# Last slab: two layer-1 chunks ahead of the last transposes, and two stores on ScalarE's queue

**Trace summary.** One profiled execution on the slowest core, in us unless ns is written; L12 is line 12 of the kernel. 1 busy time (PEld: TensorE's weight loads), 2 busy tenths in 40 slices (PEclk: granted clock), 3 DMA queues, 4 the chain that ended last, 5 costly groups with the idle time before them and its releaser, 6 DMA issues.

```text
span 393.2 us, 8750 instructions
## 1 busy us (share of the span) xinstructions
PE 356.1 (91%) x3088; PEld 350.4 (89%) x3088; DVE 193.0 (49%) x518; ACT 162.2 (41%) x300; POOL 273.5 (70%) x279
## 2 busy tenths in 40 slices
PE   0564889999999999999999999999999999994997
PEld 0563879999999999999999989999999989994986
DVE  0497524774347542764167433774067533751053
ACT  2352574245523744345523633354523533242412
POOL 4777777777777777777777777777777777774000
PEclk9988798999999999999999999999999999998799
DMA  8999341543253423532253424431252124324030
GB/s 187 247 251 279 73 107 46 126 114 87 64 127 97 100 65 85 140 93 53 65 127 97 95 67 99 125 99 48 67 132 77 47 67 109 103 53 78 0 75 1
DMA packets 46977, 39.04 MB, mean 99 GB/s; under 512 B 33462, under 2 KB 39854, under 8 KB 46962
## 3 DMA queue, kind: packets, MB, share of 16 engines
q1 hardware_dynamic: 37642, 18.95, 19.8%
q0 software_dynamic: 8704, 17.84, 17.5%
q10 hardware_dynamic: 616, 2.05, 1.9%
HBM read 33.06 MB, written 5.76 MB: 99 GB/s over the span
## 4 chain that ended last, share of the span: by engine, by line
PE 59%; POOL 19%; issue 7%; SPq 7%; DMA 6%; ACT 1%; POOLq 0%; DVE 0%
PE lookup L670 24%; POOL rows L391 19%; PE gram L705 18%; PE lookup L686 5%; SPq L288 5%; DMA hot_ids<-ids 3%; PE mlp L729 3%; PE mlp L730 3%; PE mlp L731 3%; PE mlp L800 1%; DMA pair_products<-stage 1%; DMA inter<-pair_products 1%; DMA rows<-tbl,idx 1%; SPq L314 1%; ACT emb L279 0%
## 5 line engine op out<-in xcount | busy, mean ns | idle before, releaser
L391 POOL DMA_INDIRECT rows<-tbl,idx x272 | 272.7, 1003 | 85.9 <-issue 82.0
L670 PE MATMUL lookup<-hot,table_high 125*128 125x256 f32 x576 | 146.0, 293 | 17.5 <-DVE table_low L551 13.3
L546 DVE TENSOR_SCALAR hot<-hot_rows 128x512 fp32r<-128x512 f16 (+1 forms) x320 | 109.3, 409 | 104.4 <-PE lookup L670 95.3
L670 PE MATMUL lookup<-hot,table_low 125*128 125x256 f32 x576 | 142.7, 287 | 0.0
L670 PEld LDWEIGHTS lookup<-hot,table_high 125*128 125x128 f32 x576 | 112.8, 196 | 19.0 <-issue 13.3
L670 PEld LDWEIGHTS lookup<-hot,table_low 125*128 125x128 f32 x576 | 112.9, 196 | 0.0
L705 PE MATMUL gram<-emb 128*108 128x104 f32 x1024 | 103.9, 264 | 1.5 <-DVE emb L279 0.9
L705 PEld LDWEIGHTS gram<-emb 128*108 128x108 f32 x1024 | 102.8, 181 | 2.1 <-issue 2.1
L455 ACT COPY stage<-gram 108x416 f32<-108x416 f32 x128 | 64.7, 505 | 39.1 <-PE gram L705 39.1
L276 ACT COPY emb<-lookup 128x512 f32<-128x512 f32 (+1 forms) x40 | 21.8, 544 | 102.7 <-PE lookup L670 102.7
L686 PE MATMUL lookup<-ident,rows 128*128 128x128 f32 x272 | 39.2, 279 | 14.5 <-ACT emb L279 8.9
(11 more groups left out here) (73 smaller groups left out, 267.1 us busy)
## 6 DMA issues: line engine op xcount, KB each, us to landing
pair_products<-stage SPq DMA_DIRECT2D x28, 175.5 KB
rows<-tbl,idx POOLq DMA_INDIRECT x272, 2.6
raw<-tbl SPq DMA_DIRECT2D x5, 448.0 KB
hot_ids<-ids SPq DMA_DIRECT2D x8, 256.0 KB, 3.3
inter<-pair_products SPq DMA_DIRECT2D x16, 117.0 KB
raw<-tbl ACTq DMA_DIRECT2D x4, 448.0 KB
hot_ids<-ids SPq DMA_DIRECT2D x8, 192.0 KB
hot_ids<-ids SPq DMA_DIRECT2D x8, 128.0 KB, 3.4
```

Source lines behind the costliest of these rows:

```text
L391: nc.gpsimd.indirect_dma_start(rows[h][:, n * EMBED:(n + 1) * EMBED], None, tables[f], bass.IndirectOffsetOnAxis(idx[:, tile, f:f + 1], ax ...
L546: nc.vector.tensor_scalar(hot[:, k, 0:n, :], hot_rows[:, first:first + n, :], float(k), None, ALU.is_equal).then_inc(hot_made, 1)
L670: last = nc.tensor.matmul(lookup[fill % LOOKUP_BANKS][:, n * SLAB:(n + 1) * SLAB], part[t][:, k * EMBED:(k + 1) * EMBED], hot[0:ROW_PARTS, ...
```

**Timings so far.**

| | us |
|---|---|
| measured, median of 3 (lowest, highest) | 396.53 (395.9, 397.41) |
| profiled execution: its time, its span | 395.19, 393.2 |
| busy: TensorE, GpSimd, VectorE, ScalarE | 356.1, 273.5, 193.0, 162.2 |
| last slab, first tile's self-products on TensorE begin | 349.01 |
| TensorE: bank 3's first transpose; second tile's self-products begin | 360.97; 362.94 |
| ScalarE: last copy of self-products begins, lasts | 371.59, 0.51 |
| TensorE: layer 3 of slab 6 (8 matmuls) begins; dense part of the last layer 1 begins | 379.33; 380.22 |
| TensorE: pair part of the last layer 1 begins, after 0.18 idle | 382.08 |
| TensorE: last matmul of the last layer 2 in the chain begins | 388.94 |

**Task.**

```python
e = jnp.stack([tbl_0[ids[:, 0]], ..., tbl_25[ids[:, 25]]], axis=1)        # 2048 x 26 x 128
combined = jnp.concatenate([dense_features[:, None, :], e], axis=1)       # 2048 x 27 x 128
interactions = jnp.einsum('bfd,bgd->bfg', combined, combined)
iu, ju = jnp.triu_indices(27, k=1)
z = jnp.concatenate([dense_features, interactions[:, iu, ju]], axis=1)
h = jnp.concatenate([z, dense_features], axis=1)                          # 2048 x 607
h = jnp.maximum(h @ W_top1 + b_top1, 0.0)                                 # 512
h = jnp.maximum(h @ W_top2 + b_top2, 0.0)                                 # 256
y = h @ W_top3
```

**Modification.** In the last slab, layer-1 chunks 1 and 2 of slab 6 go between bank 2 and bank 3 of the second tile's transposes, on TensorE and, with their evacuations and splits, on ScalarE and VectorE. The four stores of the second tile are divided: SyncE's queue issues two, ScalarE's queue the other two, after ScalarE's last copy and ahead of its evacuation of chunk 3. `store_products` moves out of the SyncE block and takes the queue and the samples. The last three pieces of the diff are ScalarE's, VectorE's and TensorE's steps.

```diff
+        def store_products(queue, tiles, samples):
+            first, n = tiles[0], len(tiles)
+            for j in samples:
...
+                queue.dma_start(dst.rearrange("(f g) q -> f g q", f=FEATURES),
+                                src.rearrange("f g h q -> f g (h q)")).then_inc(products_stored, 16)
...
                 if is_last(slab):
                     sp.wait_ge(gram_emptied, total(slab, GRAM_FILLS, GRAM_TILE_FILLS))
-                    store_products([0])
+                    store_products(sp, [0], range(GROUP))
                     sp.wait_ge(gram_emptied, total(slab, GRAM_FILLS, GRAM_FILLS))
-                    store_products([1])
+                    store_products(sp, [1], range(GROUP // 2))
...
                 if is_last(slab):
-                    empty_tile(slab, 1, *range(TILE_FILLS))
+                    empty_tile(slab, 1, *range(TILE_FILLS - 2))
+                    mlp_of_previous(1, 2)
+                    empty_tile(slab, 1, *range(TILE_FILLS - 2, TILE_FILLS))
                     gram_evacuate(slab, 1)
-                    mlp_of_previous(*range(1, MLP_FILLS))
+                    act.wait_ge(gram_emptied, SLABS * GRAM_FILLS)
+                    store_products(act, [1], range(GROUP // 2, GROUP))
+                    mlp_of_previous(*range(3, MLP_FILLS))
...
                 if is_last(slab):
-                    empty_tile(slab, 1, *range(TILE_FILLS))
-                    for m in range(1, H1C):
-                        split_h1_of_previous(m)
+                    empty_tile(slab, 1, *range(TILE_FILLS - 2))
+                    split_h1_of_previous(1)
+                    split_h1_of_previous(2)
+                    empty_tile(slab, 1, *range(TILE_FILLS - 2, TILE_FILLS))
+                    split_h1_of_previous(3)
...
                 if is_last(slab):
-                    transposes(slab, 1, *range(TILE_FILLS))
+                    transposes(slab, 1, *range(TILE_FILLS - 2))
+                    of_previous(layer1, 1, 2)
+                    transposes(slab, 1, *range(TILE_FILLS - 2, TILE_FILLS))
                     self_products(slab, 1)
-                    of_previous(layer1, 1, 2, 3)
+                    of_previous(layer1, 3)
                     of_previous(layer2, 0, 1)
```

More of the change, by code:

```diff
@@ L288, in load_table @@
                 queue.dma_start(raw[t][part, :], src[part, :]).then_inc(raw_loaded[t], 16)
+        def store_products(queue, tiles, samples):
+            first, n = tiles[0], len(tiles)
+            for j in samples:
+                dst = scratch[:, j * GROUPS + first * QUARTER:j * GROUPS + (first + n) * QUARTER]
+                src = stage_v[j:BLOCK:GROUP, j:BLOCK_COLS:GROUP, first:first + n, :]
+                queue.dma_start(dst.rearrange("(f g) q -> f g q", f=FEATURES),
+                                src.rearrange("f g h q -> f g (h q)")).then_inc(products_stored, 16)
         @block.sync
@@ L306, in load_hot_ids @@
                              ).then_inc(hot_ids_loaded[part], 16)
[L308 to L315, removed]
             def bounce(slab):
@@ L321, in bounce @@
                     sp.wait_ge(gram_emptied, total(slab, GRAM_FILLS, GRAM_TILE_FILLS))
-                    store_products([0])
+                    store_products(sp, [0], range(GROUP))
                     sp.wait_ge(gram_emptied, total(slab, GRAM_FILLS, GRAM_FILLS))
-                    store_products([1])
+                    store_products(sp, [1], range(GROUP // 2))
                 else:
                     sp.wait_ge(gram_emptied, total(slab, GRAM_FILLS, GRAM_FILLS))
-                    store_products([0, 1])
+                    store_products(sp, [0, 1], range(GROUP))
                 stored = 2 * STORES if is_last(slab) else STORES
```

**Estimate beforehand.** Bound near the end by the last slab's chain of gathers, transposes, self-products, stores, loads, layer 1. Sum: 396.5 - 0.2 - 2.5 - 1.2 + 1.8 = 394.4 us, 8 in 10 within 392.3 to 396.6.

**Effect.** Change in run time: -0.37%.

| | us | ratio to before, 95% interval |
|---|---|---|
| before, median of 22 runs (lowest, highest) | 396.89 (394.88, 399.53) | |
| changed, median of 22 runs (lowest, highest) | 395.59 (392.83, 398.75) | 0.9963 [0.9945, 0.9982] |
| changed, profiled execution: its time, its span | 398.29, 396.5 | |

The change makes the kernel faster by 0.37%, about 1.5 us; forecast were 394.4 us and 2.1 us. The profiled execution is among the slowest of the 22, so its trace shows how the change can go badly, not what it brings on average.

The account below looks back on a forecast made before the run.

Parts of the forecast that it names:

- The self-products win 2.5 us if the clock holds, at odds of 60%: Last slab's second tile: self-products fall from 8.7 to 6.2 us if the clock stays at 2.4 GHz, saving 2.5 us; about 60%.
- Two queues win 1.2 us of the stores: Second tile's four stores: the last starts up to 1.7 us sooner, transfers overlap more, so 1.2 us is saved.
- An idle time of about 2 us at the end, and 1.8 us lost there: Before the last layer 1: TensorE idles roughly 2 us in place of 0.2, the clock falls, costing 1.8 us.
- The store term: Stores of the last slab's second tile: dividing them between two queues saves 1.2 us.
- The two clock terms: Last slab: 2.5 us saved in the second tile's self-products, 1.8 us lost by a slower clock at the end.
- The earlier start of the self-products: Last slab's second tile: self-products start only about 0.2 us sooner, since the gathers don't come earlier.
- The case of both clocks falling: Clock falls in both gaps: self-products gain nothing, the end loses up to 2.4 us, giving 397.2 us; strongest opposite case.

**Why the prediction had the direction right and two of its terms wrong.**

The main cause of the outcome: ahead of the second tile's self-products TensorE stands idle for 4.4 us, its clock falls to 1.2 GHz, and 64 self-products take 8.6 us in place of 6.3. Filling the gap with 3.9 us of matmuls of no use, in the kernel before and with nothing else changed, gave 394.0 us, 0.9925 of before [0.9898, 0.9951]: holding this clock alone is worth as much as was hoped of the whole change. The change fills 2.9 us and leaves 1.6 idle; the clock still fell there in both of its traces, though, to judge by the mean clock of whole executions, not in all executions. It also opens a new idle time of 2 us at the end. So it wins in a part of its executions: of the first 22, the 10 with the highest mean clock took 393.9 us in the median, the other 12 took 396.6, close to the 396.9 of before. Together that is 0.9963 [0.9945, 0.9982] and, measured again, 0.9943 [0.9912, 0.9974].

- **The self-products win 2.5 us if the clock holds, at odds of 60%.** The size was nearly right: with the first gap of the changed kernel filled up they took 6.31 us at a mean granted clock of 1.00, 8.63 before, so 2.3 us. The odds are not settled. In both traces of the changed kernel the clock fell (9.1 us at 0.68, 8.8 at 0.71); by the mean clock of whole executions 15 to 25 of 34 can be ones in which it held. The Trainium skill, TensorE: Matmul & The Clock Gate, section "Part 1: The HAM clock gate (the "warmup" mystery)", says that the monitor that sets the clock runs freely and isn't reset when a kernel starts, so that one kernel can fare differently from run to run. The two traces agree at the end of the kernel: 1.9 us of idle time each, the clock at a mean of 0.80 after one and at 1.00 after the other.
- **Two queues win 1.2 us of the stores.** This step failed. The last store started 1.6 us sooner and took 1.4 us longer; from release to the last landing it was 5.94 us in place of 6.11, and 6.10 with the four stores put back on one queue. The DMA engines moved the same 2,844 small packets at the same rate of about 100 GB/s either way. The time was taken from the issue of the stores, which was hidden behind their transfer. The Trainium skill, DMA: Bandwidth & Descriptors, section "Issuing engines are not separate DMA queues", says that transfers end up on the same 16 engines whichever engine starts them; this case's 5.94 against 6.11 us agrees.
- **The second queue has no other effect.** This wasn't said, but the sum assumed it. Putting the four stores of the changed kernel back on SyncE's queue gave 397.45 us, ratio 1.0002 [0.9973, 1.0032], so that the change's gain was no longer seen, though the intervals touch. ScalarE, not held for the 1.85 us of issuing, evacuated chunk 3 at 0.9 us after its last copy in place of 2.0; TensorE ended its work behind the stores sooner and idled 2.95 us before the pair part of the last layer 1, and in that trace the last layers took 10.0 us at a mean clock of 0.68.
- **An idle time of about 2 us at the end, and 1.8 us lost there.** The idle time came out at 1.98 us, but by luck. The stores were to take 1.2 us off the wait and took 0.17, which by the forecast's own reckoning makes it 2.9 us, and it was 2.95 with the stores on one queue; issuing from ScalarE, which wasn't reckoned with, delayed TensorE's work behind the stores by about 1 us and so took the rest away. The loss was 8.6 - 7.0 = 1.6 us in the trace in which the clock fell; in the second trace it was nothing (7.04 us from the first pair matmul to the last of layer 2, before 6.99). Filling the end alone brought no measurable time over the change (0.9957 [0.9927, 0.9987]); what the end costs on average is open.
- **The sum.** A gain of 2.1 us was forecast, 1.5 measured; of the 1.2 us between 394.4 and 395.59 us, 0.4 lies in the time of before, 396.53 in the forecast and 396.89 in the 22 runs. The store term was 1.0 us too large. The two clock terms, of opposite sign, stand in the sum in full, while as far as traces and mean clocks tell each applies to a part of the executions only; that the sum came so near is in part luck and proves no single term. The earlier start of the self-products, 0.2 us in the sum, did not show: from the start of the last gather it was 3.67 us, before 3.69. The case of both clocks falling was put at 397.2 us, but its terms, 396.5 - 0.2 - 1.2 + 2.4, give 397.5.

**What to carry to other kernels.**

Here an idle time of TensorE cost twice, once itself (4.4 us) and once in the clock of what followed (2.3 us), and work moved into it could pay by the second part only: weigh what stays idle and which new idle time the moved work leaves behind. Where the work to be moved is short, matmuls that compute nothing may do as well as the move: here they gave 3.0 us and the move 1.5 to 2.3, with intervals that overlap. They must end before the awaited data land, or they delay what they were to speed up. Before a second queue is given to a row of transfers, compare the time of their issue with that of the transfers. Here the transfers ran without a break at about 100 GB/s with one queue or two; the second won 0.17 us and held ScalarE for 1.85.

**What the runs showed of the hardware.**

The granted clock can fall after TensorE is at work again. Busy time of TensorE by half microseconds in the kernel after: bounds, length, busy time, PEclk, DMA share, GB/s.

```profile
362.00:362.50 0.50, 0.00 (x0) 1.00 0.77 128
362.50:363.00 0.50, 0.48 (x4) 1.00 0.44 121
363.00:363.50 0.50, 0.18 (x2) 0.96 0.00 0
363.50:364.00 0.50, 0.47 (x1) 0.50 0.00 0
```

The idle time ended at 362.5, and the fall came about 1 us later, among the transposes; from there to 370 us all matmuls, the first part of the self-products among them, ran at 1.2 GHz.

Nor did a second queue raise the rate of stores in 128-byte packets (0.18 MB in 1,422 packets for each queue). Busy share of the DMA engines by whole microseconds in the stores, first before, then after: bounds, length, PEclk, DMA share, GB/s.

```profile
375.00:376.00 1.00, 1.00 0.65 102
376.00:377.00 1.00, 1.00 0.67 103
```

```profile
376.50:377.50 1.00, 1.00 0.65 93
377.50:378.50 1.00, 1.00 0.71 107
```

The rate stays near 100 GB/s with the share at 0.65 to 0.71, so the number of queues that feed the engines is not what limits these stores; what does is not shown.
